# Another order of the same operations on four engines, and other PSUM banks, in a fused retention and mixture-of-experts kernel

## The chip, the cores and the metric

The kernel runs on one core of one Trainium2 chip. The metric is the device time of the whole program in microseconds (us). Five engines work side by side: TensorE (PE), VectorE (DVE), ScalarE (ACT), GpSimd (POOL), and SyncE (SP), which here only issues DMAs. Each engine runs its own instruction list in the order in which it is written, and the engines meet at semaphores. PE writes into PSUM, which has eight banks of 128 x 512 fp32 values; ACT and DVE read them, POOL cannot.

## The reference

The input x is 8 x 512 x 128. It is layer-normed to xn, and the result is x + A(xn) + F(xn). A is a stack of four blocks with a dense retention, F a layer of eight experts of which each token uses two.

```python
def _retention(x, wkqv):
    k, q, v = jnp.split(x @ wkqv, 3, axis=-1)
    qkt = jnp.einsum('bid,bjd->bij', q, k) / jnp.sqrt(jnp.float32(d))
    row_norm = 1.0 + jnp.sqrt(jnp.arange(s, dtype=x.dtype))[None, :, None]
    r = jnp.tril(qkt) / row_norm
    denom = jnp.clip(jnp.abs(r.sum(-1, keepdims=True)), 1.0, None)
    return jnp.einsum('bij,bjd->bid', r / denom, v)

def block(h, p):
    r = _retention(h, wk)
    a, gate = jnp.split(r @ w1 + b1, 2, axis=-1)
    m = _groupnorm1(a * jax.nn.silu(gate) @ w2 + b2, gg, gb)
    y = m + h
    f = jax.nn.gelu(y @ wf1 + bf1_, approximate=False) @ wf2 + bf2_
    return _layernorm(f + y, lg, lb)

# F: logits = xn Wg; the two best experts, softmax over them; sum of their (xn We + be)
```

## The kernel before

The work is cut into 32 **items**: item n is batch row n % 8 in layer n // 8. Beside them stand 32 chunks of 128 tokens for the experts; chunk n rides along with item n. Each engine has a function `slot(n)`, called for n = 0, 1, 2, ...; in it a line `step(op, n - d)` asks for operation `op` of item n - d, if there is such an item. So d is the **distance** of an operation, the place of its line in `slot` is its order within the slot, and the two together are the whole schedule of the engine. Single pieces of preparation (turning inputs and weights, folding weights, routing, ACT's conversions) stand in `slot` under `if n == ...`.

An item goes through these steps (engine, line of the operation in parentheses):
- `gram` (PE L344) makes running sums of earlier tokens; DVE adds them up in `past_first`, `past_second`, `past_third` (L948, L952, L957). `project` (PE L337) makes G, which ACT copies (`set_gt`, L672); `score` (PE L354), and `mask` on DVE (L963).
- `attend_first`, `attend_second`, `attend_rest` (PE L360, L362) write the sums of the retention into `pair`, which is banks 0 and 1. DVE takes the `denominators` (L969 to L973) and divides: `divide_first` signals `o_half`, `divide_second` signals `o_set` (both L978). `turn_o` (PE L386) transposes; ACT rounds (`round_ot`, L678), DVE takes the rest (`rest_of_ot`, L989).
- `mix_a`, `mix_gate` (PE L276, L277, L280), `set_a_in` and `set_tanh` (ACT L683, L689), `gate` and `gate_more` (DVE L996, L1002), `mix_out` (PE L410).
- The group norm: `group_stats` (DVE L1006), `group_aggr` (L1010), `group_means` (L1015, L1016), `group_means_rest` (L1021), `group_mean` (PE L417), `group_dev` and `group_parts` (DVE), `group_var` (PE L421), `group_veps` (DVE L1047, signals `gn_veps`), `group_factor` (POOL L1253), `group_scale`, `group_coef` (DVE), `set_hg` (ACT L700), `set_y` (DVE L1065).
- `feed_a`, `feed_b` (PE, same helper as the mix), `set_gelu_a`, `set_gelu_b` (ACT L726 and L718), `back_b`, `back_a` (PE L444, L448) into bank 1, `set_z` (DVE L1074), `turn_z` (PE L284), then the layer norm: `norm_stats`, `norm_aggr` (DVE L1080, L1087), `norm_veps` (ACT L732), `norm_factor` (POOL L1258), `set_v` (ACT L740), `turn_v` (PE L284), `set_vt` (ACT L748).
- Of the experts: `ask_experts_a`, `ask_experts_b` (PE), `weigh_a`, `weigh_b` (DVE L1097), three sums on POOL, `add_experts` (DVE L1111), and for each fourth chunk `route_bias` (PE L467) with `add_biases` (DVE L1118). At the end `scale_last` and `add_result` (DVE L1123, L1129; six of the eight on POOL).

A bank has several tenants in turn. Before PE writes into one it waits for the reader of the tenant before; in this kernel those waits are the calls of `vacated`. The choice of the two best experts (`choose_two`, DVE L876 to L897, then `exponentials` on ACT L642, `set_route`, `spread_route` on ACT L646) is done once for all tokens, when the eighth set of logits (`ask_gate(7)`, PE L296, and `set_logits(3)`, ACT L638) is there.

## Time and profile before

| | before |
|---|---|
| device time, median of 3 runs | 445.12 us (445.11, 445.12, 447.94) |
| span of the profiled execution | 446.3 us |
| time of the profiled execution itself | not given apart from its span |
| instructions | 8380 |
| PE busy | 427.3 us, 96% |
| PE weight loads busy | 329.7 us, 74% |
| DVE busy | 386.5 us, 87% |
| ACT busy | 265.6 us, 60% |
| POOL busy | 240.0 us, 54% |
| chain that ended last | PE 86%, DVE 6%, POOL 3%, issue 2%, ACT 2% |

The chain row is the work that ended last, followed back step by step to what released it. A busy PE is one that has a matmul open: the ends of matmuls are modelled, so the start of one and the end of the one before it overlap, and a short wait shows as less idle time than it is. DMA is busy in the first 22 us (inputs and weights) and hardly after.

### The profile page before, as it was taken

The numbers are of one execution on the slowest core, as the hardware profiler recorded it, in microseconds if no ns is written. First come the engines' busy times: TensorE is split into PE (matmuls) and PEld (weight loads), VectorE is DVE, ScalarE is ACT, GpSimd is POOL, SyncE is SP. The second block draws the span as 40 slices with busy tenths as digits, with TensorE's granted clock in tenths as the row PEclk, the third lists the DMA queues.
The fourth block names the chain that finished last, engine by engine and source line by source line (L and its number), as shares of the span: only waits on it lengthen the run. The fifth ranks groups of instructions, "written<-read, shape, count | busy, mean of one in ns | idle before, by whom it ended". The sixth has DMA issues, their size and how long they took to land.

```text
span 446.3 us, 8380 instructions
## 1 busy us (share of the span) xinstructions
PE 427.3 (96%) x2356; PEld 329.7 (74%) x2356; DVE 386.5 (87%) x1347; ACT 265.6 (60%) x543; POOL 240.0 (54%) x287
## 2 busy tenths in 40 slices
PE   8999999999999999999999999999999999999770
PEld 8888866787777877777777777777787777766440
DVE  5777899999889988899988889898999888999673
ACT  2766576656655566666565556666656555657442
POOL 3687215446464765644544345554454444778793
PEclk9999989999999999999999999999999999999895
DMA  8800000000000000000000000000000000000002
GB/s 241 262 3 1 2 0 1 1 1 1 2 0 1 1 1 3 0 1 1 2 1 2 0 1 1 1 3 0 0 2 1 0 4 0 26 24 25 24 24 71
DMA packets 13500, 8.23 MB, mean 18 GB/s; under 512 B 608, under 2 KB 13456, under 8 KB 13456
## 3 DMA queue, kind: packets, MB, share of 16 engines
q1 hardware_dynamic: 13376, 7.68, 5.7%
q8 instruction: 20, 0.33, 0.3%
q14 instruction: 24, 0.20, 0.2%
q10 hardware_dynamic: 80, 0.02, 0.0%
HBM read 5.60 MB, written 2.10 MB: 17 GB/s over the span
## 4 chain that ended last, share of the span: by engine, by line
PE 86%; DVE 6%; POOL 3%; issue 2%; ACT 2%; DVEq 0%; POOLq 0%; ACTq 0%
PE bank L277 7%; PE bank L276 7%; PE bank L280 7%; PE pair L444 6%; PE pair L448 6%; PE bank L354 6%; PE pair L360 6%; PE bank L410 6%; PE bank L284 6%; PE bank L337 6%; PE pair L362 5%; PE bank L344 4%; PE bank L386 3%; PE pair L488 2%; PE pair L276 2%
## 5 line engine op out<-in xcount | busy, mean ns | idle before, releaser
L1253 POOL TENSOR_TENSOR gn_r<-gn_v,minus_half 128x1 f32<-128x1 f32 x32 | 29.2, 913 | 119.9 <-DVE gn_v L1047 119.9
L1279 POOL TENSOR_TENSOR y_part<-y,y_part 128x512 fp32r<-128x512 f32 x32 | 40.6, 1270 | 38.0 <-ACT y_part L707 38.0
L1295 POOL TENSOR_TENSOR sum_four<-prod 128x512 f32<-128x512 f32 x32 | 40.7, 1272 | 22.1 <-DVE prod L1097 20.5
L360 PEld LDWEIGHTS pair<-va,scores 128*128 128x128 f32 x256 | 41.2, 191 | 15.3 <-issue 15.3
L683 ACT ACTIVATE a_in<-bank,params 128x512 f32<-128x512 f32 x32 | 22.0, 686 | 47.9 <-PE bank L280 47.9
L360 PE MATMUL pair<-va,scores 128*128 128x129 f32 x256 | 49.5, 275 | 0.0
L740 ACT ACTIVATE va<-bank,ln_off,ln_r 128x128 f32<-128x128 f32 x128 | 48.2, 458 | 1.1
L276 PE MATMUL bank<-y_part,f_w 128*128 128x512 f32 x64 | 38.3, 598 | 0.0
L689 ACT ACTIVATE tanh_g<-bank,params 128x512 f32<-128x512 f32 x32 | 22.0, 687 | 25.7 <-PE bank L280 25.7
L362 PE MATMUL pair<-past,gt 128*128 128x129 f32 x192 | 37.1, 275 | 0.0
L678 ACT CAST ot<-bank 128x512 fp32r<-128x512 f32 x32 | 18.7, 584 | 31.0 <-PE bank L386 31.0
L444 PE MATMUL pair<-gelu,wf 128*128 128x512 f32 x64 | 35.7, 641 | 0.7 <-ACT gelu L718 0.4
L354 PEld LDWEIGHTS bank<-gt,vt 128*128 128x128 f32 x256 | 33.4, 191 | 2.6
L448 PE MATMUL pair<-gelu,wf 128*128 128x512 f32 x64 | 35.2, 631 | 0.0
L410 PE MATMUL bank<-mixed,wm 128*128 128x512 f32 x64 | 32.9, 596 | 1.4 <-DVE y L1065 1.4
L354 PE MATMUL bank<-gt,vt 128*128 128x128 f32 x256 | 33.8, 275 | 0.0
L1258 POOL TENSOR_TENSOR ln_r<-ln_v,minus_half 128x4 f32<-128x4 f32 x32 | 32.9, 1029 | 0.7 <-ACT ln_v L732 0.7
L989 DVE TENSOR_TENSOR ot<-bank,ot 128x512 fp32r<-128x512 f32 x32 | 22.1, 691 | 12.7 <-ACT ot L678 12.5
L337 PE MATMUL bank<-vt,a_w 128*128 128x512 f32 x64 | 32.7, 593 | 0.0
L1006 DVE BATCH_NORM_STATS2 gn_st<-bank 128x6 f32<-128x512 f32 x32 | 22.3, 696 | 10.5 <-PE bank L410 10.4
L276 PE MATMUL bank<-ot,b_w 128*128 128x512 f32 x64 | 30.4, 475 | 0.3 <-DVE ot L989 0.3
L1080 DVE BATCH_NORM_STATS2 ln_st<-bank 128x6 f32<-128x128 f32 x128 | 28.2, 283 | 2.3 <-PE bank L284 2.3
(179 smaller groups left out, 1251.9 us busy)
## 6 DMA issues: line engine op xcount, KB each, us to landing
x_in<-in_L_attn_x_dram SPq DMA_DIRECT2D x8, 256.0 KB, 5.1
out_dram<-x_in SPq DMA_DIRECT2D x8, 256.0 KB, 2.3
wf<-in_L_attn_Wf_dram SPq DMA_DIRECT2D x2, 512.0 KB, 6.5
kqv<-in_L_attn_Wkqv_dram SPq DMA_DIRECT2D x1, 576.0 KB, 7.1
gelu<-in_L_ffn_We_dram SPq DMA_DIRECT2D x1, 512.0 KB, 8.0
wm<-in_L_attn_Wm_dram SPq DMA_DIRECT2D x1, 384.0 KB, 7.4
wm<-in_L_attn_Wm_dram SPq DMA_DIRECT2D x1, 256.0 KB, 4.4
zt<-in_L_ffn_be_dram SPq DMA_DIRECT2D x16, 4.0 KB
```

The source lines that it names most:

```text
L276: pe.matmul(dst, weights(0), moving(0), start=True, stop=False)
L337: pe.matmul(G_BANK[:, :], a_w[:, l, :], vt[:, k, :], start=True, stop=True).then_inc(g_done, 1)
L354: mm = pe.matmul(SCORE_BANK[:, of], vt[:, k, of], gt[:, n % 2, of], start=True, stop=True)
L360: mm = pe.matmul(dst, scores[:, n % 2, of], va[:, n % NB, c, 0:D + 1], start=True, stop=(c == 0))
L362: mm = pe.matmul(dst, gt[:, n % 2, of], past[:, n % 3, c - 1, 0:D + 1], start=False, stop=True)
L410: pe.matmul(MIXED_BANK[:, :], wm2[:, n // NB, :], mixed[:, :], start=True, stop=True).then_inc(mixed_done, 1)
L444: pe.matmul(BACK_BANK[:, :], wf2[:, n // NB, 1, :], gelu[:, n % 2, 1, :], start=True, stop=False)
L448: pe.matmul(BACK_BANK[:, :], wf2[:, n // NB, 0, :], gelu[:, n % 2, 0, :], start=False, stop=True).then_inc(f2_done, 1)
L740: last = act.activation(va[:, n % NB, c, 0:D], Z_BANK[:, c * P:(c + 1) * P], ACT.Identity, bias=ln_off[:, i, c:c + 1], scale=ln_r[:, i, c: ...
L1258: pool.tensor_tensor(ln_r[:, n % 2, :], ln_v[:, n % 2, :], minus_half[:, :], ALU.pow).then_inc(ln_rstd, 1)
L1279: pool.tensor_tensor(y_part[:, 1, :], y[:, n % 2, :], y_part[:, 0, :].bitcast(F32), ALU.subtract).then_inc(y_rest, 1)
L1295: pool.tensor_tensor(sum_four[:, :, :], prod[:, 0:4, :], prod[:, 4:8, :], ALU.add).then_inc(four_set, 1)
```

## The change

No operation is added or taken away. What changes:

1. Eight PSUM roles get another bank; the biases move from bank 3 to bank 1, `turn_v` and the second half of the experts to bank 0, `turn_o` and the first half of the experts to bank 2.
2. `vacated` is replaced by `free`, and the waits name the readers of the new tenants.
3. The order of all steps in the four `slot` functions, and the distances. On PE every distance is one more, but that of `route_bias`, which goes from 11 to 14. The stretch before the first slots is written as slots of negative number.
4. Two more waits on ACT for item 0 (`halves_set`, `params_set`).

```diff
-        G_BANK = banks[2]
+        G_BANK = banks[4]
-        OT_BANK = banks[4]
+        OT_BANK = banks[2]
-        FEED_B_BANK = banks[2]
-        FEED_A_BANK = banks[7]
+        FEED_B_BANK = banks[7]
+        FEED_A_BANK = banks[4]
-        V_BANK = banks[2]
-        EXPERT_A_BANK = banks[0]
-        EXPERT_B_BANK = banks[4]
-        BIAS_BANK = banks[3]
+        V_BANK = banks[0]
+        EXPERT_A_BANK = banks[2]
+        EXPERT_B_BANK = banks[0]
+        BIAS_BANK = banks[1]
...
+            def free(n, first, end, done, ahead):
+
+                if first <= n < end:
+                    pe.wait_ge(done, n + ahead)
...
             def project(n):
-                vacated(n, (gelu_b, 5), (scores_set, 1), at=((3, xt_set, 7), (4, kqv_shifted, 3),))
+                free(n, 3, 4, a_in_set, -2)
+                free(n, 4, 5, gn_veps, -3)
+                free(n, 5, 32, gelu_a, -4)
...
             def feed_a(n):
-                vacated(n, (gated_set, -2), (gelu_a, 1))
+                free(n, 0, 31, gn_veps, 2)
                 feed(n, FEED_A_BANK, slice(0, D), f1a_done)
 
             def back_b(n):
                 pe.wait_ge(gelu_b, n + 1)
-                vacated(n, (o_set, -4), (z_set, 1))
+                free(n, 1, 28, o_set, 5)
+                free(n, 29, 30, bias_set, -22)
```

`vacated(n, (o_set, -4), ...)` and `free(n, 1, 28, o_set, 5)` ask `back_b(n)` for the same thing: `o_set` of item n + 4.

The steps of a slot on PE, in order, with their distances:

```
before: [route_bias 11, each 4th] back_b 9, turn_v 11, ask_experts_a 9, group_var 7, back_a 9, feed_a 8,
        ask_experts_b 9, feed_b 8, turn_z 9, gram 2, attend_first 4, turn_o 5, attend_second 4, project 3,
        mix_out 6, attend_rest 4, mix_a 5, score 3, mix_gate 5, group_mean 6
after:  back_b 10, turn_v 12, back_a 10, group_var 8, ask_experts_a 10, feed_a 9, ask_experts_b 10,
        feed_b 9, turn_z 10, project 4, [route_bias 14, each 4th] turn_o 6, gram 3, attend_first 5,
        attend_second 5, mix_out 7, attend_rest 5, mix_a 6, score 4, mix_gate 6, group_mean 7
```

On DVE:

```
before: denominators 13, group_means 15, divide_first 13, group_means_rest 15, divide_second 13, mask 12,
        group_dev 15, group_parts 15, [add_biases 19] group_parts_rest 15, gate 14, scale_last 22,
        add_experts 19, group_veps 15, gate_more 14, set_z 17, group_scale 15, group_coef 15, weigh_a 17,
        weigh_b 17, set_y 15, norm_stats 17, add_result 35, past_first 10, rest_of_ot 13, norm_aggr 17,
        past_second 10, group_stats 14, past_third 10, group_aggr 14
after:  weigh_a 17, weigh_b 17, set_y 15, [add_biases 21] norm_stats 17, add_result 22, rest_of_ot 13,
        past_first 10, group_stats 14, past_second 10, norm_aggr 17, group_aggr 14, denominators 12,
        past_third 10, scale_last 21, group_means 14, divide_first 12, group_means_rest 14,
        divide_second 12, mask 11, group_dev 14, group_parts 14, add_experts 21, group_parts_rest 14,
        gate 13, group_veps 14, set_z 16, gate_more 13, group_scale 14, group_coef 14
```

On ACT (after): set_gelu_a 16, set_hg 15, set_gelu_b 16, round_ot 13, set_gt 11, round_y 15, norm_veps 17, set_a_in 13, set_tanh 13, set_v 17, set_vt 18. On POOL (after): sum_to_one 43, group_factor 39, sum_to_two 42, sum_to_four 41, rest_of_y 39, norm_factor 41.

Of the single pieces these are named below. On PE in slot 9 after the change: `turn_in(7)`, `shift_weights(3)`, `group_var(1)`, `ask_gate(6)`, `ask_gate(7)`, `feed_a(0)`, `feed_b(0)`, `project(5)`, and later in the slot `mix_out(2)`. On ACT `exponentials()` is now the last step of slot 15, and `set_gelu_a(0)` comes in slot 16; before, `exponentials()` stood in slot 14 behind `set_gelu_a(0)`, `set_hg(1)` and `set_gelu_b(0)`.

```diff
             def slot(n):
...
+                step(set_gelu_a, n - 16)
...
                 if n == 15:
                     exponentials()
-                step(round_y, n - 13)
```

At the start PE does 26 of its 28 dummy matmuls (`keep_busy`) ahead of `turn_kqv(0)`, where it did 14 of them ahead of it before, and waits for `params_set` ahead of the last two.

## Rows read from the trace of the kernel before

**Rows 1.** Windows: length; busy us (count) of PE, PEld, DVE, ACT, POOL; PEclk, DMA, GB/s.
```profile
0.00:84.00 84.00, 80.91 (x502) 67.27 (x503) 69.77 (x260) 49.35 (x104) 42.26 (x53) 0.98 0.23 68
84.00:396.00 312.00, 312.00 (x1728) 240.98 (x1727) 280.56 (x967) 191.79 (x384) 159.88 (x191) 1.00 0.01 2
396.00:436.30 40.30, 34.37 (x129) 21.42 (x128) 32.04 (x110) 22.42 (x49) 34.47 (x41) 0.96 0.10 30
```
**Rows 2.** Waits of PE: us in total, times, longest.
```profile
PE bank L417 <- DVE gn_m L1021: 2.1, 3, 1.7
```
**Rows 3.** Windows around the two falls of the clock.
```profile
51.50:54.90 3.40, 3.40 (x27) 2.98 (x26) 2.97 (x9) 1.56 (x4) 0.80 (x1) 1.00 0.01 2
54.90:58.40 3.50, 3.50 (x13) 2.82 (x12) 3.16 (x9) 2.88 (x4) 0.13 (x1) 0.51 0.02 5
...
416.70:420.20 3.50, 3.38 (x7) 2.07 (x8) 1.32 (x7) 1.71 (x5) 1.67 (x3) 0.51 0.21 68
```
**Rows 4.** Timeline of PE, mix_out to back_b of one slot: start, duration, operation.
```profile
211.82 1.02 PE L410 MATMUL bank<-mixed,wm 128*128 128x512 f32 x2
...
213.80 0.40 PE L277 MATMUL bank<-ot,b_w 128*128 128x512 f32 x1
214.04 0.39 PE L280 MATMUL bank<-ot,b_w 128*128 128x512 f32 x1
...
215.85 0.17 PE L417 MATMUL bank<-gn_m,mean_r 128*128 128x2 f32 x1
215.88 0.68 PE L444 MATMUL pair<-gelu,wf 128*128 128x512 f32 x1
```
**Rows 5.** Timeline of DVE in the same slot.
```profile
211.93 0.37 DVE L1087 BATCH_NORM_AGGREGATE ln_mv<-ln_st 128x2 f32<-128x6 f32 x4
212.22 0.26 DVE L952 TENSOR_TENSOR past<-past,bank 128x129 f32<-128x129 f32 x1
212.88 0.70 DVE L1006 BATCH_NORM_STATS2 gn_st<-bank 128x6 f32<-128x512 f32 x1 [0.40 <-PE bank L410]
213.49 0.27 DVE L957 TENSOR_TENSOR past<-past,bank 128x129 f32<-128x129 f32 x1
213.68 0.17 DVE L1010 BATCH_NORM_AGGREGATE gn_mv<-gn_st 128x2 f32<-128x6 f32 x1
...
214.93 0.41 DVE L978 TENSOR_TENSOR o_tok<-pair,den 128x256 f32<-128x256 f32 x1
```
**Rows 6.** Timeline of all engines at the one wait of back_b for `o_set`.
```profile
66.62 0.41 DVE L978 TENSOR_TENSOR o_tok<-pair,den 128x256 f32<-128x256 f32 x1
...
66.76 0.27 PE L417 MATMUL bank<-gn_m,mean_r 128*128 128x2 f32 x1 [0.26 <-DVE gn_m L1021]
...
67.19 1.10 PE L444 MATMUL pair<-gelu,wf 128*128 128x512 f32 x2 [0.15 <-DVE o_tok L978]
```
**Rows 7.** Timeline of all engines around the choice of the experts.
```profile
53.42 1.04 PE L296 MATMUL bank<-gate_w,vt 128*128 128x8 f32 x8
...
54.72 1.28 ACT L726 ACT_TABLE_LOAD   x1
...
55.51 0.41 DVE L876 TENSOR_REDUCE best<-logits 128x32 f32<-128x256 f32 x1
...
56.02 0.69 ACT L726 ACTIVATE gelu<-bank,params 128x512 f32<-128x512 f32 x1
...
56.29 0.42 DVE L880 TENSOR_TENSOR prod<-logits,best 128x256 f32<-128x256 f32 x1
...
61.08 0.74 DVE L1065 SCALAR_TENSOR_TENSOR y<-bank,gn_s,hg 128x512 f32<-128x512 f32 x1
...
61.93 0.42 ACT L642 ACTIVATE prod<-prod 128x256 f32<-128x256 f32 x1
```
**Rows 8.** Timeline of DVE at the end.
```profile
440.57 0.29 DVE L1111 TENSOR_TENSOR x_in<-x_in,sum_one 128x128 f32<-128x128 f32 x1 [2.77 <-POOL sum_one L1305]
440.78 1.29 DVE L1123 TENSOR_TENSOR va<-va,ln_bc 128x512 f32<-128x512 f32 x2
```

More of the change, by code:

```diff
@@ L257, in _ @@
         def _(pe):
-            def vacated(n, *tenants, at=()):
-                for item, reader, count in at:
-                    if item == n:
-                        if reader is not None:
-                            pe.wait_ge(reader, count)
-                        return
-                for reader, back, *items in tenants:
-                    items = items[0] if items else range(ITEMS)
-                    if n - back in items:
-                        pe.wait_ge(reader, items.index(n - back) + 1)
-                        return
+            def free(n, first, end, done, ahead):
+                if first <= n < end:
+                    pe.wait_ge(done, n + ahead)
             def product(dst, weights, moving, rest=None):
@@ new lines, in slot @@
+            def slot(n):
+                if n == -23:
+                    keep_busy(14, banks[0])
+                if n == 8:
+                    pe.wait_ge(o_set, 3)
+                    fold(1, banks[1])
+                step(back_b, n - 10)
+                if n == -10:
+                    pe.wait_ge(kqv_t_set, 1)
+                    fold(0, banks[3])
+                step(turn_v, n - 12, 0, 24)
+                if n == 6:
+                    ask_gate(3, banks[6])
+                if n == 9:
+                    pe.wait_ge(o_set, 4)
+                    turn_in(7, banks[0])
+                if n == -20:
+                    keep_busy(7, banks[0])
+                if n == 8:
+                    pe.wait_ge(xt_set, 6)
+                    ask_gate(4, banks[5])
+                if n == 9:
+                    pe.wait_ge(scores_set, 5)
+                    shift_weights(3, banks[2])
+                step(back_a, n - 10)
+                step(group_var, n - 8)
+                if n == 9:
@@ new lines, in slot @@
+                if n == 7:
+                    pe.wait_ge(logits_set, 1)
+                    turn_in(5, banks[5])
+                step(ask_experts_a, n - 10)
+                if n == 9:
+                    ask_gate(7, banks[3])
+                if n == 7:
+                    pe.wait_ge(o_set, 2)
+                    turn_kqv(1, banks[0])
+                step(feed_a, n - 9)
+                if n == 21:
+                    pe.wait_ge(z_set, 12)
+                    turn_kqv(3, banks[1])
+                if n == 8:
+                    turn_in(6, banks[0])
@@ new lines, in slot @@
+                if n == -1:
+                    turn_in(1, banks[0])
+                if n == 10:
+                    pe.wait_ge(expert_set, 2)
+                    turn_route(1, banks[3])
+                step(ask_experts_b, n - 10)
+                if n == -16:
+                    turn_kqv(0, banks[3])
+                step(feed_b, n - 9)
+                if n == 8:
+                    ask_gate(5, banks[5])
+                step(turn_z, n - 10)
+                if n == -8:
+                    pe.wait_ge(params_set, 1)
+                    keep_busy(2, banks[0])
@@ L541, in slot @@
+                step(gram, n - 3)
+                step(attend_first, n - 5)
                 if n == 6:
                     pe.wait_ge(kqv_shifted, 1)
[L543 to L546 removed]
+                    turn_experts(0, banks[3])
                 if n == 9:
[L548 to L552 removed]
@@ L610, in _ @@
-            for n in range(ITEMS + 11):
+                    turn_kqv(2, banks[5])
+                step(attend_second, n - 5)
+                step(mix_out, n - 7)
+                step(attend_rest, n - 5)
+                if n == 9:
+                    pe.wait_ge(kqv_t_set, 3)
+                    fold(2, banks[5])
+                step(mix_a, n - 6)
+                if n == 4:
+                    pe.wait_ge(b_set, 1)
+                    turn_in(3, banks[3])
+                step(score, n - 4)
@@ L611, in _ @@
+                step(mix_gate, n - 6)
+                if n == -10:
+                    turn_gate(banks[6])
+                step(group_mean, n - 7)
+                if n == 9:
+                    pe.wait_ge(o_set, 5)
+                    turn_route(0, banks[0])
+            for n in range(-23, 43):
                 slot(n)
@@ L835, in slot @@
[L835 to L840 removed]
+                    exponentials()
+            for n in range(-16, 49):
                 slot(n)
@@ L1394, in _ @@
+                step(norm_factor, n - 41)
+                if n == 40:
+                    round_xn(7)
+            for n in range(-67, 75):
                 slot(n)
```

666 lines of the change are left out of this document (317 added, 349 removed).

## The prediction

> **What bounds the kernel now.** I read the windows first. Between 84 and 396 us PE is busy for 312.00 of 312.00 us, DVE for 280.56 [rows 1]. So this stretch, 70% of the span, is bound by PE, and an order of the same matmuls can't shorten it: only a new wait can change it. What can be won lies outside: PE is idle for 84.00 - 80.91 = 3.1 us in the first 84 us, for 40.30 - 34.37 = 5.9 us between 396 and 436, and then only the end of the last item is left, 10.0 us in which PE does nothing [rows 1]. The list of PE's waits says the same in small: the sum of three waits for the group means is 2.1 us, 1.7 of it in one, and no entry is above 2.3 [rows 2]. Third, the granted clock. It falls twice to the lower of its two levels, 1.2 instead of 2.4 GHz: 0.51 over 54.9 to 58.4, and again over 416.7 to 420.2 [rows 3]. Ahead of the first fall PE was busy for 3.40 of 3.40 us, but in the eight-column matmuls of the logits [rows 3, 7]; ahead of the second lies the 1.7 us wait [rows 2]. Each costs half of some 3.4 us on a bound PE, 1.7 us.
>
> **The steady stretch, part by part.** PE's distances all go up by one, so between PE steps nothing is nearer or farther in slots; what counts is the order inside the slot, and how DVE and ACT are laid against it. I laid one slot down with the durations of the trace, and looked for each wait of PE at what must be done for it. Most get as much room as before or more: `project` comes before `turn_o` and so leaves ACT more time for G; `back_a` ahead of `group_var` gives DVE about 0.2 us more; `feed_a` now waits for `gn_veps` of the same slot, with an estimated 0.25 us to spare, since `ask_experts_a` stands between; `attend_first` waits in each fourth slot for `bias_set`, with an estimated 0.1 us to spare. POOL is busy for half the time [rows 1], and its order within the slot feeds steps that are needed almost a slot later. The banks themselves cost nothing: they only choose which reader is waited for. The moved `route_bias` costs PE what it cost before.
>
> One wait does not fit any more. `back_b` writes the bank from which DVE has just divided, and waits for `o_set` of the item whose `attend_rest` ran in the slot before. Both orders have this wait, and the PE steps from `mix_out` to `back_b` are the same six in both. In the trace `mix_out` starts at 211.82 and `back_b` at 215.88, 4.06 us later [rows 4]. DVE can't start `group_stats` before the product is there, at 212.88, and ends `divide_second` at 214.93 + 0.41 = 215.34, which is 3.52 us after `mix_out` started [rows 5]. So the room is 0.54 us. From DVE's end to PE's start 67.19 - (66.62 + 0.41) = 0.16 us pass where PE really waits for it [rows 6]. Before, `norm_aggr` and `past_second` stood ahead of `group_stats`, in time in which DVE would have sat idle (0.40 us of it are left [rows 5]). After, they stand behind it, on the path. Their price is the distance from start to start: 212.22 - 211.93 = 0.29 for `norm_aggr`, and 0.19 for `past_second`, as for its twin `past_third` (213.68 - 213.49) [rows 5]. The sum: 3.52 + 0.29 + 0.19 + 0.16 = 4.16, against 4.06. PE waits for 0.10 us in each slot. `free` asks for `o_set` for items 1 to 27, so 27 x 0.10 = 2.7 us. Behind the waiting `back_b` all of PE is queued, and nothing gives the time back, since PE bounds. Bounds: at best the two steps hide in DVE's waits for semaphores, 0; at worst they cost their full durations, 0.37 + 0.26 [rows 5], which gives 0.25 a slot and 6.8 us. I take the middle, because start-to-start distances are what DVE shows everywhere in the slot.
>
> **The fill.** Up to slot 8 I find the same matmuls in nearly the same time. New are about 0.4 us in which `fold(0)` waits for ACT's copy of the turned weights, since 12 more dummies stand ahead of `turn_kqv(0)`, and about 0.3 us for `params_set`; some waits for inputs go. The price of slot 9 is larger. ACT has `exponentials()` ahead of `set_gelu_a(0)` now, and `project(5)` waits for `gelu_a` of item 0. After the last logits (end of the eight matmuls, 53.42 + 1.04) ACT needs about 0.3 us to copy them; the choice then takes 56.29 + 0.42 - 55.51 = 1.20 us until the exponential can start; that takes 0.42; the table for gelu 56.02 - 54.72 = 1.30; gelu 0.69 [rows 7]; the wake 0.16. That is 4.1 us, and PE has only `feed_a(0)` and `feed_b(0)` in between, six matmuls at 0.24 from start to start [rows 4], 1.4 us. So PE waits for about 2.7 us. In return `mix_out(2)` no longer waits for y behind the choice: that chain takes 61.08 + 0.74 - 55.51 = 6.3 us [rows 7], and PE is late enough. After so long a wait I expect the clock to fall again for some 3.4 us; the rows show it after a 1.7 us wait, and even without one [rows 2, 3], so 1.7 us are lost as before. The Trainium skill, "TensorE: Matmul & The Clock Gate", Part 1, says that the gate follows how busy PE has been recently; by that rule the fall comes, and the trace's second fall agrees. Without it my sum would be 1.7 us lower. Fill in sum: new waits of 0.4 + 0.3 + 2.7 + 0.3 (`mix_gate(3)` behind the choice) = 3.7 against waits of before worth 3.1 - 1.2 (the start, common to both) = 1.9 in the idle column, and some 0.25 more at each of five waits, which the modelled ends hide (`back_b` starts 0.43 after L417, where 0.03 is usual, and shows 0.15 [rows 4, 6]): 3.15. So +0.6 us.
>
> **The drain.** The chains from group norm to y and through the layer norm stay. `group_var` comes an estimated 0.1 us later in a slot, twice on the path: +0.2. At the very end DVE idles for 2.77 us and then does `scale_last` for two items in 1.29 us [rows 8]; after, the first of them goes into that idle time, which takes 0.65 off the end. `route_bias` and `add_biases` of the last row move behind the last `turn_z`, but fill DVE's idle 2.77 us. The fall of the clock stays. In sum -0.5 us.
>
> **The sum** against the profiled execution: +2.7 + 0.6 - 0.5 = +2.8 us, 446.3 to 449.1. The profiled span is 1.2 us above the median of the runs, so on the median's scale 445.1 + 2.8 = 447.9 us.
>
> **The rivals.**
> 1. The wait of `back_b` does not appear, because DVE saves elsewhere in the chain. For it: it is only 0.10 us over the edge. Against it: in the trace the chain takes the same time in every full slot. Time: 445.1 + 0.6 - 0.5 = 445.2. Chance 0.22.
> 2. Slower: the same place, `back_b` behind `divide_second`, with the upper price, 0.25 us a slot: 6.8 + 0.1 = +6.9, 452.0 us. It decides (over 1%) from 0.16 us a slot. For it: instructions that wait for one another show their full duration; against it: these two wait for nothing that is near. Chance 0.20.
> 3. The choice costs more: `exponentials` needs a table of its own (1.30 us by the row of the other load [rows 7]), and `set_gelu_a(0)` comes 1.3 us later: 449.2. Before, tanh ran ahead of everything on the first table, and if that one holds exp too there is no load. Chance 0.05. The Trainium skill, "ScalarE: Activation LUTs", "Table sets: the hidden batching unit", puts exp and tanh into one set, which speaks against this rival; but its section "What ACT_TABLE_LOAD costs" has about 2.66 us for a switch, where the row has 1.30, and with its price the gelu would also come 1.36 us later, 449.3 in sum.
> 4. Faster: the waits at the choice are covered and neither fall of the clock comes back, and DVE saves its 0.10: -1.1 in the fill, -0.5 - 1.7 in the drain: -3.3, 441.8. For it: the place of a fall is not tied to one wait. Against it: the long wait in slot 9. Chance 0.08.
>
> **How the numbers follow.** The forecast, 447.9, has 0.45 (446.5 to 449.8 by itself). The range reaches from a fill without a fall and a small wait, 443.0, to a little over rival 2, 452.5; below it lies most of rival 4, above it a worse rival 2. Under 1% (4.45 us, about what a measurement of this kernel tells from no change) stay the forecast, rivals 1 and 3 and nearly all of 4: 0.68. Slower by over 1%: rival 2 and the upper edge of the forecast, 0.26. Faster: 0.06.
>
> **What would show it.** In the profile after: PE no longer at 100% between 84 and 396, but with an idle 0.1 us before L444 in each slot, released by DVE's L978; period per item longer by as much; `divide_second` ending 4.0 us after the start of `mix_out`; one idle stretch of 2.7 us before a `project` near 55 us, released by ACT's gelu; two table loads instead of four; the clock low once after it and once in the drain; the last DVE row 0.6 us nearer to the end of PE. The prediction is wrong if PE waits in the steady slots for something else (then a room that I called large was not), or if the span between the first and the last full slot does not grow at all.

## The result, and the profile after

| | before | after |
|---|---|---|
| device time, median (lowest to highest, runs) | 445.44 us (445.05 to 449.05, 15) | 449.38 us (447.62 to 452.12, 15) |
| ratio to before | | 1.0069, 95% interval 1.0046 to 1.0092 |
| span of the profiled execution (its own time) | 446.3 us | 447.5 us (449.31) |
| PE, DVE, ACT, POOL busy | 427.3, 386.5, 265.6, 240.0 us | 427.3, 383.1, 259.6, 244.8 us |

The change costs 0.7%, which lies within the 1% that was called no change, and 1.5 us above the forecast. In all runs here, the time is the span and about 1.8 us. One thing is needed to understand the numbers: the runs of the kernel before fall into two groups by the granted clock of the whole run, near 445.2 us (clock 0.990 or 0.991) and near 448.3 us (0.979 to 0.984), so that its median depends on how many of either there are. In a later series of 35 runs there were 14 of the first and 21 of the second. The profile that the prediction rests on has two falls of the clock [rows 3] and a span of 446.3 us, so it is of the second group: of the three runs shown only that of 447.94 us comes near its span and 1.8 us.

First the windows of the profile after (length; busy us and count of PE, PEld, DVE, ACT, POOL; PEclk, DMA share, GB/s), against [rows 1]:

```profile
0.00:84.00 84.00, 79.94 (x495) 66.16 (x495) 69.01 (x255) 45.58 (x102) 44.95 (x56) 0.94 0.22 68
84.00:396.00 312.00, 312.00 (x1720) 239.16 (x1720) 271.79 (x960) 188.11 (x383) 158.38 (x184) 1.00 0.01 2
396.00:437.00 41.00, 34.53 (x141) 21.75 (x139) 35.97 (x116) 23.93 (x52) 36.12 (x42) 1.00 0.08 26
437.00:447.50 10.50, 0.86 (x5) 0.58 (x5) 6.30 (x18) 2.00 (x6) 5.31 (x7) 0.61 0.23 75
```

The middle stretch reads 312.00 of 312.00 as before, so the forecast wait isn't to be seen in busy times. The first stretch has a lower clock (0.94 for 0.98), the third a higher one (1.00 for 0.96).

The waits of PE after (us in total, times, longest), against [rows 2]:

```profile
PE bank L343 <- ACT gelu L756: 2.1, 1, 2.1
PE bank L273 <- ACT va L770: 2.0, 2, 1.5
PE bank L441 <- DVE gn_m L1060: 1.8, 1, 1.8
```

The first is new: `project(5)` waits for `gelu_a(0)`. To place the time I follow five marks: the starts of `mix_out` of items 1, 2, 3 and 27 and of the last `turn_z`, all on PE, from the timelines. The column "before again" is the unchanged kernel profiled once more, this time without a fall of the clock before the end.

| us | before (two falls) | before again (no fall) | after |
|---|---|---|---|
| `mix_out(1)` | 47.79 | 46.76 | 45.84 |
| `mix_out(2)` | 61.97 | 60.94 | 64.32 |
| `mix_out(3)` | 76.44 | 75.27 | 78.15 |
| `mix_out(27)` | 372.57 | 371.39 | 375.36 |
| last `turn_z` | 435.66 | 432.88 | 437.12 |
| span | 446.3 | 443.5 | 447.5 |
| `mix_out(3)` to `(27)` | 296.13 | 296.12 | 297.21 |

Against the unfallen trace, after is 2.88 us behind at `mix_out(3)`, 1.09 more at `mix_out(27)`, 0.27 more at the last `turn_z`, and 0.24 less in the tail: 4.0 us. So most of the loss is in the fill. At `mix_out(1)` after is still 0.92 us ahead, with PE's steps in another order; it then loses 3.80 us up to `mix_out(3)`.

The two executions of the kernel before differ by more than the falls. They are 1.03 us apart at `mix_out(1)` already, where neither has had a fall. It arises in PE's dummy matmuls at the start, which come at about 7 a microsecond at first and later at 11 or 12; here is the same microsecond in before, then in before again:

```profile
5.00:6.00 1.00, 1.00 (x6) 1.00 (x6) 0.15 (x1) 0.67 (x1) 0.70 (x1) 1.00 0.97 299
5.00:6.00 1.00, 1.00 (x11) 1.00 (x11) 0.04 (x1) 0.66 (x1) 0.81 (x1) 1.00 0.96 291
```

PEclk reads 1.00 in both, so no row shows whether the slower pace is the lower clock. From `mix_out(1)` to `(3)` it is 28.65 and 28.51 us: the fall at 54.9 cost 0.14 us there, since `mix_out(2)` then waited 0.67 us for y and not 2.25. From `mix_out(27)` to the last `turn_z` it is 63.09 and 61.49: the fall in the drain cost 1.6 us.

### The profile page after: what moved, and what is told of

Its sections match the earlier page's. It is cut to its first block, busy times and chain, and to the rows that moved or that the text cites. A ratio compares the mean times of both kernels' runs of the same rounds, so it can differ in the third digit from the quotient of the medians.

```text
span 447.5 us, 8299 instructions
## 1 busy us (share of the span) xinstructions
PE 427.3 (95%) x2356; PEld 327.6 (73%) x2356; DVE 383.1 (86%) x1347; ACT 259.6 (58%) x541; POOL 244.8 (55%) x287
## 4 chain that ended last, share of the span: by engine, by line
PE 86%; DVE 6%; issue 3%; POOL 2%; ACT 1%; DVEq 0%; POOLq 0%; ACTq 0%
PE bank L265 8%; PE bank L269 7%; PE bank L266 7%; PE bank L343 6%; PE pair L367 6%; PE bank L361 6%; PE pair L469 6%; PE bank L433 6%; PE pair L473 5%; PE bank L352 5%; PE pair L369 5%; PE bank L273 3%; PE bank L406 3%; PE pair L273 3%; PE pair L516 2%
## 5 line engine op out<-in xcount | busy, mean ns | idle before, releaser
L1294 POOL TENSOR_TENSOR gn_r<-gn_v,minus_half 128x1 f32<-128x1 f32 x32 | 17.6, 549 | 76.6 <-DVE gn_v L1086 76.6
L367 PEld LDWEIGHTS pair<-va,scores 128*128 128x128 f32 x256 | 39.1, 193 | 14.3 <-issue 14.3
L367 PE MATMUL pair<-va,scores 128*128 128x129 f32 x256 | 44.8, 276 | 0.0
L762 ACT ACTIVATE ln_v<-ln_mv,epsilon 128x4 f32<-128x4 f32 x32 | 9.5, 298 | 54.6 <-DVE ln_mv L1126 54.6
L756 ACT ACTIVATE gelu<-bank,params 128x512 f32<-128x512 f32 x32 | 22.0, 689 | 31.2 <-PE bank L269 31.2
L1341 POOL TENSOR_TENSOR sum_two<-sum_four 128x256 f32<-128x256 f32 x32 | 37.1, 1160 | 0.0
L343 PE MATMUL bank<-vt,a_w 128*128 128x512 f32 x64 | 33.9, 613 | 2.1 <-ACT gelu L756 2.1
L469 PE MATMUL pair<-gelu,wf 128*128 128x512 f32 x64 | 35.1, 630 | 0.8 <-ACT gelu L748 0.8
L473 PE MATMUL pair<-gelu,wf 128*128 128x512 f32 x64 | 32.7, 593 | 0.0
```

The costliest lines, as they stand in the source:

```text
L343: pe.matmul(G_BANK[:, :], a_w[:, l, :], vt[:, k, :], start=True, stop=True).then_inc(g_done, 1)
L367: mm = pe.matmul(dst, scores[:, n % 2, of], va[:, n % NB, c, 0:D + 1], start=True, stop=(c == 0))
L469: pe.matmul(BACK_BANK[:, :], wf2[:, n // NB, 1, :], gelu[:, n % 2, 1, :], start=True, stop=False)
L473: pe.matmul(BACK_BANK[:, :], wf2[:, n // NB, 0, :], gelu[:, n % 2, 0, :], start=False, stop=True).then_inc(f2_done, 1)
L1341: pool.tensor_tensor(sum_two[:, n % 2], sum_four[:, 0:2, :], sum_four[:, 2:4, :], ALU.add).then_inc(two_set, 1)
```

## The experiments

**The waits of the steady slots.** Theory W: `back_b` waits for `divide_second`, which DVE now ends later. It was tried by putting the two DVE steps back in after, by moving them alone in before, and by loading DVE in both.

`a_dve_order`, on after:

```diff
-                step(group_stats, n - 14)
                 step(past_second, n - 10)
                 step(norm_aggr, n - 17)
+                step(group_stats, n - 14)
```

> The kernel after, with past_second and norm_aggr moved back ahead of group_stats on VectorE and nothing else. Theory W (each full slot loses 0.05 us because back_b waits for divide_second): back_b starts 4.05 us after mix_out again instead of 4.10, the period of a slot is 12.25 instead of 12.30, and the whole is 27 x 0.05 = 1.3 us faster than the kernel after, about 448.1 us. Rival C (the difference is made in the fill and by the clock alone): no change, 449.4 us.

`b_dve_order`, on before:

```diff
-                step(norm_aggr, n - 17)
...
-                step(past_second, n - 10)
                 step(group_stats, n - 14)
+                step(past_second, n - 10)
+                step(norm_aggr, n - 17)
```

> The kernel before, with past_second and norm_aggr moved behind group_stats on VectorE, as in the kernel after, and nothing else. Theory W: divide_second ends about 3.96 us after the start of mix_out instead of 3.52, back_b waits in the three of four slots that have no route_bias ahead of it, by 0.05 us each: 20 x 0.05 = 1.0 us slower than the kernel before, 446.4 us. Rival (the wait is hidden in this order): 445.4 us.

`a_more_dve` and `b_more_dve`, one DVE instruction more in each slot, which clears a tile of 128 x 192 that nothing reads:

```diff
                 step(group_aggr, n - 14)
+                if 0 <= n - 14 < ITEMS:
+                    dve.memset(scratch[:, :], 0.0)
```

> The kernel after, with one more VectorE memset of 128x192 fp32 into an unused tile behind group_aggr of each item, some 0.26 us from start to start. Theory W (the chain from mix_out over VectorE to back_b is the bound of each full slot now): every us on it shows in full: period 12.56 instead of 12.30, 27 x 0.26 = 7.0 us slower than the kernel after, about 456.5 us. Rival (the chain only grazes PE's own time): under 2 us, 451 us.

> The kernel before with the same extra VectorE memset of 128x192 fp32 behind group_aggr of each item. Theory W: divide_second ends 3.78 us after the start of mix_out, 0.15 of wake makes 3.93, PE needs 4.05: the 0.38 us of room take it, no change, period 12.25. Rival (VectorE, at 87 percent, is a second bound, so any added work shows): 0.26 us per slot, some 7 us slower than the kernel before.

> The kernel before, unchanged. Its runs so far lie in two groups, near 445.2 and near 448.3 us. Theory K (the groups differ by the falls of TensorE's clock alone): a run near 445.2 shows a mean granted clock of 0.990, one near 448.3 shows 0.980 to 0.984, and a profile of the first kind has no fall of the clock between 50 and 60 us nor in the drain, and the same waits otherwise. Rival: the groups differ in a wait of an engine or in a DMA, at the same clock.

What was measured (`divide_second` ends, and `back_b` starts, so long after `mix_out` starts, in a full slot):

| | median us (runs), ratio to before | divide ends | back_b | `mix_out(3)` to `(27)` |
|---|---|---|---|---|
| before again, unchanged | 447.24 (12), 0.9992 [0.9961, 1.0023] | +3.52 | +4.05 | 296.12 |
| before, memset more | 446.44 (10), 1.0003 [0.997, 1.0035] | +3.67 | +4.05 | 296.11 |
| after, two steps back | 449.98 (12), 1.005 [1.0025, 1.0074] | +3.73 | +4.06 | 296.39 |
| before, two steps moved | 448.36 (12), 1.003 [1.0006, 1.0055] | +3.96 | +4.11 | 297.22 |
| after | 449.38 (15), 1.0069 [1.0046, 1.0092] | +3.96 | +4.11 | 297.21 |
| after, memset more | 454.99 (4), 1.0171 [1.0125, 1.0217] | +4.14 | +4.29 | 301.65 |

The expectation of `b_again` is met in the clocks (0.990 near 445.2, 0.980 to 0.984 near 448.3), but the falls are not the whole difference, as said above.

This is one line with a knee. While DVE ends before about 3.90, PE goes at its own pace; beyond it `back_b` starts 0.15 us behind DVE. The two steps alone, moved in before, give after's 297.2 to the hundredth. The memset adds 0.15 us to DVE's path in before and costs nothing, it adds 0.18 in after (0.26 was expected) and costs 24 x 0.185 = 4.4 us there. Theory W is shown, in place, mechanism and size: 1.1 us in the steady part. The whole times followed it less well. The median of the kernel with the two steps put back is no lower than after's, though its steady part is 0.8 us shorter; its trace has a fall of the clock in the drain that after's doesn't, and its lowest run is 448.18. And before with the two steps moved was expected at 446.4 and took 448.36, with no run under 447.67: its trace stands 1.18 us behind before again at `mix_out(1)` and 0.29 more at `mix_out(3)`, ahead of the steady part. Medians of 12 don't resolve 0.8 us here; the marks of the traces do.

**The stall of the fill.** `a_exp_later`, on after:

```diff
-                if n == 15:
-                    exponentials()
...
                 step(set_gelu_b, n - 16)
+                if n == 16:
+                    exponentials()
```

> The kernel after, with the exponential of the expert choice moved on ScalarE from the end of slot 15 to behind gelu_b of item 0 in slot 16, as in the kernel before. Theory E (project waits for a gelu that stands behind the exponential, and the clock falls in that wait): the wait of 2.1 us before project is gone, two more table loads come, and mix_out of item 2 waits for y instead, by under 1 us; the low clock lasts 3.4 us or is absent instead of 10.2; in sum 2 to 4 us faster than the kernel after, about 446.5 us. Rival M (the wait only moves, since the choice chain on VectorE takes 6.3 us in any order): mix_out of item 2 waits over 2 us, no change, 449.4 us.

It took 450.25 us (449.6 to 455.92, 12 runs), ratio 1.008 [1.0047, 1.0112]. The wait of `project(5)` is gone, and another stands in its place, on PE's timeline (start, duration, operation, idle before it and its releaser):

```profile
63.00 1.55 PE L433 MATMUL bank<-mixed,wm 128*128 128x512 f32 x2 [3.22 <-DVE y L1104]
```

`mix_out(2)` starts 1.3 us earlier than in after and `mix_out(3)` 0.4 later, at 78.56, with the clock low again for 3.4 us behind this wait. So the stall isn't the cause by itself: if PE doesn't wait for the gelu, it waits for `set_y(1)`, which DVE does behind `choose_two`. The rival that the wait only moves was right.

`a_fill_dummies`, on after:

```diff
+                if n == 9:
+                    keep_busy(12, banks[0])
                 step(project, n - 4)
```

> The kernel after, with 12 dummy matmuls (128x128 fp32, results unused) on TensorE just ahead of project(5), where it waits. They take 2.6 us at 2.4 GHz, as long as the wait. Theory E (the low clock follows the wait): project starts at the same time as before or 0.2 us later, but the clock does not fall for 10.2 us, so 2 to 4 us are won against the kernel after: about 446.5 us. Rival D (the clock falls by itself, as it fell in the kernel before after a fully busy stretch; it had fallen at 53.6 us, before the wait): the fall stays, the dummies run at half clock and push project back by up to 2.6 us: 449.4 to 452 us.

449.73 us (449.14 to 450.73, 12 runs), ratio 1.0062 [1.0038, 1.0085]. The clock still falls, at about 54.2, but for 3.4 us where after has 10.2; `mix_out(3)` comes to 77.32, 0.83 earlier. The profiled execution then has a fall of 3.4 us in the drain too. And `mix_out(2)` waits 0.59 us for `set_y(1)` here as well, with the clock already back. Rival D was right that the fall stays.

That a long fall comes from the stall isn't shown, though. The trace of `a_dve_order` has the fill of after, with an even longer stall, and no fall there at all; its window of the stall, and the two waits of PE:

```profile
54.00:58.00 4.00, 1.28 (x6) 0.71 (x4) 3.84 (x7) 2.21 (x4) 3.84 (x4) 1.00 0.00 0
```

```profile
58.35 1.10 PE L343 MATMUL bank<-vt,a_w 128*128 128x512 f32 x2 [3.07 <-ACT gelu L756]
63.54 1.10 PE L433 MATMUL bank<-mixed,wm 128*128 128x512 f32 x2 [1.55 <-DVE y L1104]
```

So this is the fill of after at the full clock: a stall of 3.07 us, and behind it still a wait of 1.55 us for y. From `mix_out(1)` to `(2)` it takes 63.54 - 46.23 = 17.31 us, and before again 14.18.

`b_exp_first`, on before:

```diff
+                if n == 14:
+                    exponentials()
                 step(set_gelu_a, n - 14)
...
-                if n == 14:
-                    exponentials()
```

> The kernel before with one edit: the exponentials ahead of gelu_a(0) on ScalarE, which is the order of the kernel after, and two table loads fewer. In the trace of the kernel before run again VectorE has the differences ready at 55.7, so the order is exponentials 55.8 to 56.2, load, gelu_a(0) from 57.5 to 58.2, and project(5), which starts at 57.66, would start 0.6 later. Theory (the stall of 2.1 in the kernel after is not the order of ScalarE alone, but that order together with a project that TensorE asks for earlier and a choose_two that VectorE starts later): the 0.6 lies within the 2.25 that TensorE waits for set_y(1) right behind, so mix_out(2) stays at 60.9 and the time the same, 445.2 without a fall. Rival (the exponentials ahead of the gelu are the whole of the stall): project(5) waits some 2 us, mix_out(2) comes 0.5 to 2 us later, the time is 0.5 to 2 us longer.

447.21 us (445.61 to 450.46, 12 runs), ratio 1.0011 [0.9983, 1.0039]. Both expectations were half right. It is `gram` (L344) that waits for `gelu_a(0)` in this kernel, not `project`, and it waits for 2.27 us and not 0.6, since PE reaches it at 55.9; `mix_out(2)` comes at 62.30, 1.4 later. But `mix_out(3)` stands at 75.41, against 75.27: the loss is made up within the slot, and the time is the same within what the medians resolve (the lowest run is 0.5 above the lowest of before in the same series). ScalarE's order, by itself, costs 0.14 us at `mix_out(3)`.

**DVE beside GpSimd.** What is left is that `set_y(1)` ends so late in after. DVE's timeline of after, around `choose_two`:

```profile
53.67 0.42 DVE L915 TENSOR_REDUCE best<-logits 128x32 f32<-128x256 f32 x1
...
54.53 0.82 DVE L919 TENSOR_TENSOR prod<-logits,best 128x256 f32<-128x256 f32 x1
55.28 1.48 DVE L922 TENSOR_TENSOR sum_four<-sum_four,const 128x256 f32<-128x256 f32 x1
56.79 0.42 DVE L924 TENSOR_REDUCE choice<-sum_four 128x32 f32<-128x256 f32 x1
57.25 0.92 DVE L926 TENSOR_TENSOR sum_one<-const,choice 128x256 f32<-128x256 f32 x1
58.20 1.38 DVE L932 SCALAR_TENSOR_TENSOR prod<-sum_one,logits 128x256 f32<-128x256 f32 x1
...
60.53 0.42 DVE L922 TENSOR_TENSOR sum_four<-sum_four,const 128x256 f32<-128x256 f32 x1
...
62.24 0.74 DVE L1104 SCALAR_TENSOR_TENSOR y<-bank,gn_s,hg 128x512 f32<-128x512 f32 x1
```

and POOL's of the same stretch:

```profile
54.27 0.81 POOL L1324 CAST bias_w<-zt 128x512 fp32r<-128x512 f32 x1
55.16 2.73 POOL L1328 TENSOR_TENSOR bias_w<-zt,bias_w 32x512 fp32r<-32x512 f32 x2
57.96 1.33 POOL L1278 TENSOR_TENSOR xn<-vt,xn 128x512 fp32r<-128x512 f32 x1
```

L922 takes 1.48 us at 55.28 and 0.42 at 60.53. From the start of `choose_two` to that of `set_y(1)` it is 62.24 - 53.67 = 8.57 us; in [rows 7] it is 61.08 - 55.51 = 5.57. In the kernel before, GpSimd works neither on `bias_w` nor on `xn` then; it did that some 20 us earlier. `b_pool_beside` brings those steps beside `choose_two`, on before, and changes nothing else:

```diff
+                if n == 20:
+                    split_biases()
+                    rest_of_xn(4)
-                if n == 17:
-                    rest_of_xn(4)
...
-                if n == 16:
-                    split_biases()
```

> The kernel before with one edit, on GpSimd: split_biases and rest_of_xn(4) asked behind group_factor(1), beside VectorE's choose_two, where the kernel after has them, instead of some 20 us earlier. Nothing else changes. In the trace of the kernel after, four of choose_two's operations take 0.82, 1.48, 0.92 and 1.38 us while GpSimd works on bias_w (54.27 to 57.9) and xn (57.96 to 59.3), and 0.42 each in the kernel before, where GpSimd is idle then; choose_two takes 8.57 us instead of 5.57. Theory P (GpSimd's work beside them is what slows these VectorE operations, and in the kernel after it is that which brings mix_out(2) and (3) later, more than the fall of the clock): here, with the order of TensorE and ScalarE untouched and without the long fall, choose_two takes 8.0 to 8.6 us, set_y(1) and with it mix_out(2) come 2.5 to 3.0 later against mix_out(1), mix_out(3) 2 to 3 later, and the runs without any fall take 447.3 to 448.2 us instead of 445.2. Rival C (the slow operations go with the fall of the clock, and choose_two stays at 5.6 without one; or they are slow and the backlog is made up before mix_out(3)): mix_out(3) stands 28.5 us behind mix_out(1) as before, and the time is the same.

451.13 us (450.01 to 452.71, 6 runs), ratio 1.0106 [1.0073, 1.014]. Its DVE, at the full clock of PE:

```profile
54.42 0.41 DVE L876 TENSOR_REDUCE best<-logits 128x32 f32<-128x256 f32 x1
54.87 1.29 DVE L878 TENSOR_TENSOR sum_four<-logits,best 128x256 f32<-128x256 f32 x1
56.08 1.50 DVE L880 TENSOR_TENSOR prod<-logits,best 128x256 f32<-128x256 f32 x1
57.50 1.49 DVE L883 TENSOR_TENSOR sum_four<-sum_four,const 128x256 f32<-128x256 f32 x1
59.02 0.42 DVE L885 TENSOR_REDUCE choice<-sum_four 128x32 f32<-128x256 f32 x1
...
63.02 0.74 DVE L1065 SCALAR_TENSOR_TENSOR y<-bank,gn_s,hg 128x512 f32<-128x512 f32 x1
```

its POOL, whose last such operation ends at 58.71, and the `mix_out(2)` that waits:

```profile
53.91 0.61 POOL L1283 CAST bias_w<-zt 128x512 fp32r<-128x512 f32 x1
54.59 2.70 POOL L1287 TENSOR_TENSOR bias_w<-zt,bias_w 32x512 fp32r<-32x512 f32 x2
57.37 1.34 POOL L1237 TENSOR_TENSOR xn<-vt,xn 128x512 fp32r<-128x512 f32 x1
```

```profile
63.91 2.04 PE L410 MATMUL bank<-mixed,wm 128*128 128x512 f32 x2 [5.28 <-DVE y L1065]
```

The mechanism of theory P is shown: `choose_two` takes 63.02 - 54.42 = 8.60 us instead of 5.57, and PE's clock has nothing to do with it, since it was 1.00 from 53 to 62, as it was in `a_dve_order`, where the same operations took 0.83 to 1.48. The slow operations all have two inputs in SBUF and run while GpSimd works, and the same ones take 0.42 once it has ended; the reduces, with one input, stay at 0.42. The Trainium skill, "SBUF — State Buffer", section "Who interferes with whom", says that a DVE instruction with two SBUF inputs contends with a GpSimd instruction that reads SBUF, and that `tensor_reduce` does not; the trace agrees, by 1.50 and 0.42. Against `mix_out(1)`, `mix_out(2)` comes 3.02 us later than in before again, about as expected (2.5 to 3.0). The rest was above it: `mix_out(3)` is at 80.03, 4.8 later, where 2 to 3 were expected. The clock falls towards the end of the wait of 5.28 us, and is low for 6.8 us. The lowest run, 450.01, is 4.5 above the lowest of before in the same series (445.48).

**The tail and the clock in the drain.** `b_tail`, on before:

```diff
-                step(scale_last, n - 22, LAST + ON_POOL)
+                step(scale_last, n - 19, LAST + ON_POOL)
...
-                step(add_result, n - 35, LAST + ON_POOL)
+                step(add_result, n - 19, LAST + ON_POOL)
```

> The kernel before, with VectorE's scale_last and add_result of the last two items at distance 19 instead of 22 and 35, so that item 30 is finished in the wait for the last layer norm, as in the kernel after. Theory T: from the end of the last turn_z to the end of the last VectorE instruction 6.3 us instead of 6.9, 0.6 us less in the whole. Rival (the output DMA of the last row bounds the end in either order): no change.

446.98 us (444.46 to 448.21, 12 runs), ratio 0.9983 [0.9951, 1.0016]. In the group at a clock of 0.991 all five runs lie between 444.46 and 444.61, where the 14 of before at 0.989 to 0.991, in the same series, lie between 445.13 and 445.86: 0.7 us gained. DVE's end, against [rows 8]:

```profile
440.92 0.69 DVE L1123 TENSOR_TENSOR va<-va,ln_bc 128x512 f32<-128x512 f32 x1 [2.16 <-ACT va L740]
441.53 0.28 DVE L1111 TENSOR_TENSOR x_in<-x_in,sum_one 128x128 f32<-128x128 f32 x1
441.92 0.69 DVE L1129 TENSOR_TENSOR x_in<-va,x_in 128x512 f32<-128x512 f32 x1
```

`b_tail_busy` adds to it, on PE, products that leave the result alone, into the wait of 1.7 us for the last group mean:

```diff
-                pe.wait_ge(gn_m_rest, n + 1)
                 vacated(n, (a_in_set, -1), (prod_b, 3))
+                if n == ITEMS - 1:
+                    for _ in range(6):
+                        pe.matmul(GN_BANK[:, 0:P], mean_of[:, :], mean_of[:, :], start=True, stop=True)
+                pe.wait_ge(gn_m_rest, n + 1)
```

> The kernel before with scale_last and add_result at distance 19 (as in the run before it) and six more products of mean_of ahead of group_mean(31), into its own bank while it waits. They leave the result alone. In the trace of the kernel before run again this wait is 1.70 us, released by VectorE at 415.62, and the fall of the granted clock in the drain of the profile before begins just behind it (416.8). Seven such products took 1.73 us at the full clock in the same trace, so six fit (1.5). Theory: the wait brings on the fall in the drain, so with it filled that fall does not come: the runs without any fall stay at 444.5 us, those of the group with falls come from 447.5 down to about 446 (a fall in the drain cost 1.6 us at the last turn_z), and the profile shows at most the fall near 55. Rival: the fall is set off by something else, as in the fill, where such products did not keep it away: the group with falls stays at 447 to 448, and its profile shows a clock of 0.66 to 0.7 between 416 and 421.

445.36 us (444.55 to 446.07, 12 runs), against 447.57 (445.1 to 449.05, 29 runs) of before in the same series: ratio 0.997 [0.9948, 0.9993]. The upper group is gone: no run is above 446.07, where 15 of the 29 of before are at 447.57 or more, and 7 of the 12 of `b_tail`, without the six products, at 446.97 or more. Seven of the 12 still show a clock of 0.985 to 0.989 and not 0.991 or 0.992, so some of them may have a fall elsewhere. The same window of the drain, first in `b_tail`, then in `b_tail_busy`:

```profile
416.00:421.00 5.00, 4.34 (x10) 2.60 (x11) 1.98 (x10) 1.71 (x5) 2.74 (x5) 0.66 0.17 54
```

```profile
416.00:421.00 5.00, 5.00 (x21) 3.48 (x22) 3.72 (x12) 3.17 (x8) 4.26 (x7) 1.00 0.17 54
```

The single profile proves little here: of the 13 other traces all have a wait of 1.7 to 2.1 us for this group mean, and the clock falls behind it in only six. What the products do is shown by the 12 runs. This is the fastest of all versions, and the only one whose interval lies below 1; 0.7 us of it is the edit of `b_tail`.

`a_order_and_busy` is after with the edits of `a_dve_order` and `a_fill_dummies` together.

> The kernel after with both edits tried alone: past_second and norm_aggr ahead of group_stats, and twelve products of mean_of ahead of project(5). Theory (a slot is bound by VectorE's divide_second, and the stall of the fill by the gelu behind the exponentials): the two gains stand in different places and add up. mix_out(3) to mix_out(27) takes 296.4 us instead of 297.2, mix_out(3) stands at 77.3 or earlier instead of 78.15, and the fastest runs come to 447.5 or less (each edit alone: 448.18 and 449.14). Rival (a fall that is kept from the fill comes in the drain, and each such fall costs as much there): the steady part is 0.8 shorter, but the median stays within 0.5 of 449.5.

448.8 us (448.01 to 451.06, 12 runs), ratio 1.0066 [1.0044, 1.0089]. The steady part is 296.36 us, `mix_out(3)` at 77.07, and still the median is 0.6 below after's: the clock falls for 3.4 us in the fill and again in the drain, behind a wait of 2.11 us for the last group mean. Both expectations hold in part: the steady gain and the earlier `mix_out(3)` are there, but the fastest run is 448.01 and not 447.5, and the drain of this trace has a fall that after's doesn't have.

## Why the prediction was right or wrong

**The steady stretch: right in place and mechanism, 2.7 us forecast, 1.1 measured.** The shape of one slot after, PE and then DVE, against [rows 4] and [rows 5]:

```profile
164.09 1.02 PE L433 MATMUL bank<-mixed,wm 128*128 128x512 f32 x2
...
168.12 0.17 PE L441 MATMUL bank<-gn_m,mean_r 128*128 128x2 f32 x1
168.20 1.10 PE L469 MATMUL pair<-gelu,wf 128*128 128x512 f32 x2
```

```profile
165.16 0.70 DVE L1045 BATCH_NORM_STATS2 gn_st<-bank 128x6 f32<-128x512 f32 x1 [0.70 <-PE bank L433]
165.77 0.27 DVE L991 TENSOR_TENSOR past<-past,bank 128x129 f32<-128x129 f32 x1
165.96 0.37 DVE L1126 BATCH_NORM_AGGREGATE ln_mv<-ln_st 128x2 f32<-128x6 f32 x4
166.25 0.15 DVE L1049 BATCH_NORM_AGGREGATE gn_mv<-gn_st 128x2 f32<-128x6 f32 x1
...
167.64 0.41 DVE L1017 TENSOR_TENSOR o_tok<-pair,den 128x256 f32<-128x256 f32 x1
```

The distances from start to start, 0.19 and 0.29, came out as priced. DVE ended at 168.05 - 164.09 = 3.96 and not 4.00, and PE followed 0.15 behind. So the wait was 4.11 - 4.06 = 0.05 instead of 0.10: a sum of four terms, held against a distance only 0.1 us shorter, was off by a twentieth of a microsecond, and was multiplied by 27. That it would show as idle time was wrong: both waits and the period's growth of 1.09 us lie inside PE's 312.00 of 312.00 busy us, because the modelled end of a matmul covers them. The distance between two starts showed it.

**The fill: the stall in its place, the chain over DVE too short; +0.6 forecast, +1.7 measured** at `mix_out(3)` (78.15 - 76.44). These 1.7 us are themselves a difference: after is 1.95 us ahead at `mix_out(1)` (45.84 against 47.79), where the forecast had it some tenths behind, and loses 3.66 from there. ScalarE after:

```profile
55.39 0.42 ACT L666 ACTIVATE prod<-prod 128x256 f32<-128x256 f32 x1 [1.75 <-DVE prod L919]
55.82 1.28 ACT L756 ACT_TABLE_LOAD   x1
57.12 0.69 ACT L756 ACTIVATE gelu<-bank,params 128x512 f32<-128x512 f32 x1
```

and PE:

```profile
55.18 0.63 PE L269 MATMUL bank<-y_part,f_w 128*128 128x512 f32 x1
57.95 2.05 PE L343 MATMUL bank<-vt,a_w 128*128 128x512 f32 x2 [2.13 <-ACT gelu L756]
```

From start to start it is 2.77 us, of which 0.42 is the matmul's own spacing at the lower clock, so the stall is 2.35; the idle column shows 2.13. Exponential, load and gelu follow as laid down, there are two table loads in all, and rival 3 fell. That 2.35 is near the forecast 2.7 is two errors against each other. From the first operation of the choice to the exponential it took 55.39 - 53.67 = 1.72 us and not 1.20, beside GpSimd; and most of the six matmuls of `feed_a(0)` and `feed_b(0)` came 0.42 apart, at the lower clock, and not 0.24. At the full clock, in `a_dve_order`, the stall shows as 3.07.

What failed is the price of the chain over DVE. The prediction took 6.3 us for it, from rows in which GpSimd was idle [rows 7], and put the steps moved on GpSimd at nothing, since POOL is busy half the time. Beside them the chain to the end of `set_y(1)` took 62.98 - 53.67 = 9.31 us. Add the wake of 0.15 and `mix_out(2)` could not have started before 63.13, 2.2 later than in the trace of before without a fall. In this execution it did not wait for y, as forecast, but only because PE was later still: it was at the lower clock for 10.24 us, where 3.4 were forecast, and came to `mix_out(2)` at 64.32, 1.2 later. At the full clock, in `a_dve_order`, it waited for y for 1.55 us, and was 3.13 us later against `mix_out(1)` than in before again. Two chains run beside each other here, PE behind the gelu and DVE behind GpSimd, and shortening one alone leaves the other: `a_exp_later` took the stall away and then waited 3.22 us for y. By an estimate from the rows of `a_dve_order`, its fill without GpSimd beside the choice would be about 2 us shorter at `mix_out(2)`: the wait of 1.55, and 0.4 of the stall, since L919 took 0.83 and not 0.42. The clock by window, after:

```profile
53.65:57.07 3.42, 2.16 (x6) 1.16 (x4) 3.33 (x5) 1.66 (x2) 3.26 (x4) 0.50 0.00 0
57.07:63.89 6.82, 5.94 (x22) 4.83 (x23) 6.48 (x13) 3.07 (x6) 2.15 (x2) 0.50 0.00 0
```

It is at the lower level, 1.2 GHz, from 53.65, which is ahead of the stall, and stays there through it. A fall between 53 and 59 us, behind the eight-column matmuls, with PE shown as busy, stands in eight of the 14 traces; the same matmuls stand in all. And neither the stall of 3.07 us in `a_dve_order` nor the wait of 2.25 us for y in before again has a fall behind it. So "the fall comes" after so long a wait was not a safe step. The Trainium skill's rule in "TensorE: Matmul & The Clock Gate", Part 1, that the gate follows how busy PE has been recently, was cited for a fall after the wait; the fall in the fill of after came before it. In the drain, where filling the wait kept the upper group of runs away, what was measured agrees with the rule.

The price of a fall was wrong too: 1.7 us each on a bound PE. The first of [rows 3] cost 0.14 us, because PE was not the bound there but waited for y, and the second 1.6.

**The drain: -0.5 forecast, -1.6 measured** in these two profiles. 1.6 of it is the fall at 416.8 [rows 3], which I kept in the sum and which this execution of after doesn't have: from `mix_out(27)` to the last `turn_z` it is 61.76, and before 63.09 with the fall, 61.49 without. So without falls after is 0.27 slower there; the forecast +0.2 for `group_var` is of that size. The end, DVE after:

```profile
440.38 0.69 DVE L1162 TENSOR_TENSOR va<-va,ln_bc 128x512 f32<-128x512 f32 x1
441.56 0.80 DVE L1150 TENSOR_TENSOR x_in<-x_in,sum_one 128x128 f32<-128x128 f32 x1 [0.49 <-POOL sum_one L1346]
442.28 0.68 DVE L1168 TENSOR_TENSOR x_in<-va,x_in 128x512 f32<-128x512 f32 x1
442.93 0.89 DVE L1162 TENSOR_TENSOR va<-va,ln_bc 128x512 f32<-128x512 f32 x1
```

`scale_last` of item 30 did go into the idle time, but of the 0.65 only 0.24 came out: the L1150 of 0.80 and the L1162 of 0.89 are slow beside GpSimd, and a wait of 0.49 for it stands between them. `b_tail`, with the same step moved alone, has the whole 0.7.

**The scale.** "The profiled span is 1.2 us above the median" compared a span with a time. The execution behind it was of the slower group, nearest to 447.94, and the sum of +2.8 belonged there. That the forecast for the median came near is partly two errors against each other: the sum is 1.6 too high for these two profiles (+1.2 measured), and the scale too low for one with falls. That is luck, and so is the cancelling within the fill.

**The rivals.** Rival 1 (no wait of `back_b`) fell: moving the two steps alone makes it. Rival 2 (0.25 a slot) fell: 0.045 a slot was measured, and 0.23 with the memset of 0.18 us added. Rival 4's half came, no fall in the drain, in the profiled execution. The larger part of the loss, in the fill, came from none of them.

**Still open.** Which executions get a fall, how long it lasts, and why the kernel after seems to have at least one in nearly all of its 15 runs (one is at 0.991, and took 447.62), isn't settled; the shares of groups differ from series to series. How PE's pace at the start comes to differ, 1.03 us at `mix_out(1)`, and which of the reordered steps brings `mix_out(1)` of after forward, was not looked into. After with GpSimd's steps moved away again was not tried, only the reverse in before, so their share in after's fill is the estimate above and not a measurement.

## What to carry to other kernels

Where an order is changed, price a step by the company it will have: a DVE operation with two SBUF inputs took up to 1.50 us instead of 0.42 beside GpSimd work that nobody had waited for, so "idle half the time" is no licence to put that work anywhere. Read short waits on a bound engine from the distance between starts and not from its busy share. And when runs fall into groups by granted clock, find the group of the profile first, then compare within a group; six products in the right wait took the highest run from 448.21 (`b_tail`) to 446.07 us, while the whole reordering lost about 4 us between traces.

## What the hardware showed that I had not expected

- Two-input DVE operations of 128 x 256 values from SBUF: 0.42 us alone, 0.82 to 1.50 beside GpSimd's two-input operations and casts (one took 0.48); reduces 0.42 in both.
- The clock of PE can fall while PE shows as fully busy, behind eight-column matmuls (3.4 us of low clock in before, 10.2 in after), and can stay up through a stall of 3.07 us (`a_dve_order`).
- A fall of 3.4 us cost 0.14 us where PE had a wait to absorb it, and 1.6 in the drain.
- PE's dummies at the start came at 6 or at 11 a microsecond between 5 and 6 us, in two executions of the same kernel.
- Filling a wait of 1.7 us with 1.5 us of matmuls took the highest run from 448.21 to 446.07 us.
- A switch of ScalarE's table took 1.28 us at every load seen.
